# Two graph layers on one core: another order for the second dense layer and the last edge stage, some result rows on VectorE

### Which function is being tuned?

```python
# layer 0: mean of the messages per (end node, type), 16 matrices
agg = segment_sum(x[src], dst * 16 + type) / max(count, 1)
y = relu(einsum('nri,rio->no', agg, W_rel) + x @ W_root + bias)
x1 = layernorm(x + y)
# layer 1: message network on the edges, update network on the nodes
h = relu(concat(x1[src], x1[dst], edge_attr) @ msg_W1 + msg_b1)
aggregated = segment_sum(h @ msg_W2 + msg_b2, dst)
u = relu(concat(x1, aggregated) @ upd_W1 + upd_b1)
updated = u @ upd_W2 + upd_b2
out = layernorm(x1 + (layernorm(x1 + updated) * gamma + beta))
```

### What does the change do?

The transfer of the edge numbers (`late_ids`) moves from SyncE's queue to ScalarE's. Groups are stored twice only once P has begun, up to 84 of them. Twelve instead of 26 or 27 steps of C stand ahead of the rest of L1. The final scale and shift of some groups of L1 (`on_vector`, picked where the planner's ScalarE is ahead of its VectorE) is made by VectorE. The planner's loads change.

```diff
@@ -44,12 +44,19 @@
 
     SORT_STEPS = 7 + 2 * 8
     L0_STEPS, L1_STEPS, C_STEPS = NG + 5, NG + 8, 2 * (NB + 5)
-    KEPT_TWICE = 56
-    C_ALONE = 26
-    LOAD = {"T": (0.1, 1.8, 2.0), "S": (6.6, 0.2, 0.6), "R": (9.0, 0.2, 1.0), "L0": (1.6, 2.9, 2.0), "L1": (3.7, 5.0, 3.8),
-            "P": (1.2, 0.0, 0.6), "J": (0.2, 1.0, 1.0), "B": (3.1, 1.0, 3.0), "A": (0.0, 0.0, 0.0), "C": (3.0, 3.3, 4.9)}
+    KEPT_TWICE = 84
+    C_ALONE = 12
+    C_LAG = 7
+    LOAD = {"T": (0.1, 1.7, 2.2), "S": (6.4, 0.2, 0.8), "R": (9.0, 0.2, 1.0), "L0": (1.8, 2.4, 1.8), "L1": (3.9, 5.2, 3.5),
+            "P": (1.1, 0.0, 0.7), "J": (0.2, 1.0, 1.0), "B": (2.9, 1.0, 3.6), "A": (0.0, 0.0, 0.0), "C": (2.7, 3.4, 4.9)}
+    ON_VECTOR = (0.9, -1.6, 0.0)
     TURN = 5.1
-    t_ready = 3.0
+
+    def puts_until(i):
+
+        return max(0, min(2 * (i - C_ALONE + 1), i - C_LAG))
+
+    t_ready = 9.0
     p_ready = t_ready + TURN * NT + 9.0
     b_ready = p_ready + TURN * NB
     a_ready = b_ready + TURN * NB
@@ -63,7 +70,7 @@
     edge_steps.sort(key=lambda s: s[0])
     for k in range(C_STEPS):
         i = k // 2
-        when = c_ready + TURN * (i + 1 + 2 * max(0, i - C_ALONE)) + (k % 2) * TURN / 2
+        when = c_ready + TURN * (i + 1 + puts_until(i - 1)) + (k % 2) * TURN / 2
         edge_steps.append((when, "C", k))
 
     PLAN = []
@@ -71,12 +78,16 @@
     done = {s: 0 for s in ("T", "S", "R", "L0", "L1", "P", "J", "B", "A", "C")}
     fused, twice, late = [], [], []
     order1 = []
+    on_vector = set()
 
     def emit(stream):
+        load = LOAD[stream]
+        if stream == "L1" and done["L1"] in on_vector:
+            load = [a + b for a, b in zip(load, ON_VECTOR)]
         PLAN.append((stream, done[stream]))
         done[stream] += 1
         for e in range(3):
-            clock[e] += LOAD[stream][e]
+            clock[e] += load[e]
 
     since_run = 0
     at_edge = 0
@@ -87,7 +98,7 @@
         if ready and stream == "P":
             ready = runs_done
         if ready and stream == "C":
-            ready = done["L0"] == L0_STEPS and (done["C"] // 2 <= C_ALONE or done["L1"] == L1_STEPS)
+            ready = done["L0"] == L0_STEPS and (done["C"] // 2 < C_ALONE or done["L1"] == L1_STEPS)
         if ready:
             emit(stream)
             at_edge += 1
@@ -115,6 +126,8 @@
                     left = [f for f in late if f not in order1]
                     g = left[0] if left else None
             if g is not None:
+                if clock[1] > clock[0]:
+                    on_vector.add(next1)
                 order1.append(g)
                 emit("L1")
                 continue
@@ -126,17 +139,18 @@
             if n < NG:
                 if done["P"] and n % 2 == 0 and n < NG - 1:
                     fused.append(n)
-                elif len(twice) < KEPT_TWICE and n < NG - 1:
+                elif len(twice) < KEPT_TWICE and done["P"] and n < NG - 1:
                     twice.append(n)
                 else:
                     late.append(n)
             emit("L0")
             since_run += 1
             continue
-        if at_edge < len(edge_steps):
+        if at_edge < len(edge_steps) and (stream != "C" or done["C"] // 2 < C_ALONE):
             now = edge_steps[at_edge][0]
         else:
             now = c_ready + 1.0
+        assert now > max(clock)
         for e in range(3):
             clock[e] = max(clock[e], now)
     assert sorted(order1) == list(range(NG)) and all(done[s] == n for s, n in (
@@ -395,6 +409,7 @@
         u_x, u_kept, u_stored = sems("u_x", L1X), sems("u_kept", L1R), sems("u_stored", L1X)
         u_v_ps, u_sq, u_root2, u_inv2, u_xb, u_q, u_r, u_stat3, u_root3, u_inv3, u_scaled3, u_o = (
             sem(f"u_{s}") for s in ("v_ps", "sq", "root2", "inv2", "xb", "q", "r", "stat3", "root3", "inv3", "scaled3", "o"))
+        u_ov = sem("u_ov")
 
         p_y = t_x
         assert PY == TX and CK == BE
@@ -410,6 +425,11 @@
         c_sq, c_root2, c_inv2, c_xb, c_q, c_r, c_stat3, c_root3, c_inv3, c_scaled3, c_o = (
             sem(f"c_{s}") for s in ("sq", "root2", "inv2", "xb", "q", "r", "stat3", "root3", "inv3", "scaled3", "o"))
         out_put = sem("out_put")
+
+        def results_written(eng, m):
+
+            after(eng, u_o, len([k for k in range(m + 1) if k not in on_vector]))
+            after(eng, u_ov, len([k for k in range(m + 1) if k in on_vector]))
 
         def after(eng, s, n):
             if n > 0:
@@ -512,7 +532,7 @@
             def store_out(m):
                 if not 0 <= m < NG:
                     return
-                sp.wait_ge(u_o, m + 1)
+                results_written(sp, m)
                 dst, rows = node_rows(out, order1[m])
                 sp.dma_start(dst, flat(ur[m % L1R])[0:rows]).then_inc(u_kept[m % L1R], 16)
 
@@ -581,9 +601,6 @@
                         sp.dma_start(inside[P:TILES], pair_y[0:TILES - P, a, P:2 * P]).then_inc(r_dma, 16)
                         sp.dma_start(linear[a, 0:1].rearrange("(a n) -> a n", a=1), edge_sent[0:1, 0:1]).then_inc(r_dma, 16)
                         sp.dma_start(linear[a, 1 + EP:2 + EP].rearrange("(a n) -> a n", a=1), edge_sent[0:1, 0:1]).then_inc(r_dma, 16)
-                    sp.wait_ge(by_type_id, 1)
-                    late_ids = y_table[0:LATE * GROUP, D + 1:D + 2].rearrange("(t p) d -> p (t d)", p=P)
-                    sp.dma_start(late_ids, id_f[:, 0:4 * LATE], allow_slow_non_contiguous=True).then_inc(t_late, 16)
                 if stage == 1:
                     sp.wait_ge(r_dma, STORED)
                     for w in range(3):
@@ -811,6 +828,7 @@
 
             pool.wait_ge(x1_put, 16 * TILES)
             kept = 0
+            assert puts_until(C_ALONE - 1) == 0
             for i in range(NB):
                 after(pool, turned_ps, turn_use["C", i - CX, 0] + 1 if i >= CX else 0)
                 for j in range(4):
@@ -819,7 +837,7 @@
                 if i == C_ALONE:
                     for s in range(L1R):
                         pool.wait_ge(u_kept[s], 16 * len(range(s, NG, L1R)))
-                while i >= C_ALONE and kept < min(2 * (i - C_ALONE + 1), i - 7):
+                while kept < puts_until(i):
                     pool.wait_ge(c_o, kept + 1)
                     for j in range(4):
                         t = 4 * kept + j
@@ -1232,7 +1250,7 @@
                     after(act, u_inv3, m - 2)
                     root(u_sd3[m % 3][:, :], u_mv[m % 3][:, :, 2]).then_inc(u_root3, 1)
                 m = n - 6
-                if 0 <= m < NG:
+                if 0 <= m < NG and m not in on_vector:
                     act.wait_ge(u_scaled3, m + 1)
                     shift_scale(ur[m % L1R], ur[m % L1R], u_nm3[m % 3], u_rs3[m % 3]).then_inc(u_o, 1)
 
@@ -1293,6 +1311,10 @@
 
             act.wait_ge(c_pool, 5)
             for stream, n in PLAN:
+                if stream == "R" and n == 0:
+                    act.wait_ge(by_type_id, 1)
+                    late_ids = y_table[0:LATE * GROUP, D + 1:D + 2].rearrange("(t p) d -> p (t d)", p=P)
+                    act.dma_start(late_ids, id_f[:, 0:4 * LATE], allow_slow_non_contiguous=True).then_inc(t_late, 16)
                 if stream == "T":
                     if n == 0:
                         act.wait_ge(by_type_src, 1)
@@ -1582,7 +1604,7 @@
                 a, b = n - 5, n - 3
                 if 0 <= a < NG:
                     dve.wait_ge(u_root3, a + 1)
-                    after(dve, u_o, a - 2)
+                    results_written(dve, a - 3)
                     dve.reciprocal(u_rs3[a % 3][:, :], u_sd3[a % 3][:, :]).then_inc(u_inv3, 1)
                 if 0 <= b < NG:
                     dve.wait_ge(u_root2, b + 1)
@@ -1606,6 +1628,13 @@
                     dve.wait_ge(u_r, b + 1)
                     after(dve, u_scaled3, b - 2)
                     two_rows(u_mv[b % 3], ur[b % L1R]).then_inc(u_stat3, 1)
+                m = n - 6
+                if 0 <= m < NG and m in on_vector:
+                    dve.wait_ge(u_scaled3, m + 1)
+                    for t in range(4):
+                        ins = ts(ur[m % L1R][:, t, :], ur[m % L1R][:, t, :], u_rs3[m % 3][:, t:t + 1], u_nm3[m % 3][:, t:t + 1],
+                                 ALU.mult, ALU.add)
+                    ins.then_inc(u_ov, 1)
 
 
             def sum_step(n):
```

### What does the profiler show before the change?

One profiled execution on the slowest core, in us unless ns is written; L12 is line 12 of the kernel. 1 busy time (PEld: TensorE's weight loads), 2 busy tenths in 40 slices (PEclk: granted clock), 3 DMA queues, 4 the chain that ended last, 5 costly groups with the idle time before them and its releaser, 6 DMA issues.

```text
span 2842.7 us, 46156 instructions
## 1 busy us (share of the span) xinstructions
PE 2144.8 (75%) x13002; PEld 1656.1 (58%) x13002; DVE 1681.3 (59%) x5161; ACT 1613.1 (57%) x5535; POOL 1445.3 (51%) x1475
## 2 busy tenths in 40 slices
PE   3125526778998999988888880999988888578785
PEld 1024425556777888876665660777766666356564
DVE  4755734446776777765557770455677777443433
ACT  0012223666775655567779990455599999634344
POOL 3077843307776565677755777533100000277776
PEclk6555566989998999988789995999999999788888
DMA  1026476897565555557764552322133343222331
GB/s 29 8 60 145 122 110 188 278 275 232 171 175 156 161 158 155 165 180 224 224 189 130 162 163 84 84 77 77 51 116 116 119 119 116 76 76 75 84 82 44
DMA packets 263628, 373.43 MB, mean 131 GB/s; under 512 B 58973, under 2 KB 118035, under 8 KB 263374
## 3 DMA queue, kind: packets, MB, share of 16 engines
q1 hardware_dynamic: 218958, 284.19, 32.8%
q0 software_dynamic: 44416, 86.28, 12.0%
HBM read 204.84 MB, written 170.43 MB: 132 GB/s over the span
## 4 chain that ended last, share of the span: by engine, by line
PE 40%; POOL 24%; issue 13%; ACT 12%; DVE 6%; SPq 3%; DMA 2%; POOLq 0%; ACTq 0%; DVEq 0%
POOL store L754 12%; POOL out L757 6%; POOL x_table L757 6%; PE bank L997 6%; PE bank L947 5%; PE bank L975 5%; ACT junk L1210 5%; PE bank L1000 4%; PE bank L951 4%; PE bank L1097 3%; ACT store L1228 2%; ACT store L1145 2%; ACT store L1152 2%; PE bank L1050 2%; PE bank L1054 2%
## 5 line engine op out<-in xcount | busy, mean ns | idle before, releaser
L1145 ACT ACTIVATE store<-bank 128x512 f32<-128x512 f32 (+2 forms) x699 | 407.2, 587 | 828.1 <-PE bank L947 667.0
L947 PE MATMUL bank<-ident,store 128*128 128x128 f32 x2368 | 422.4, 314 | 256.2 <-DMA store<-x_table,src_i 161.0
L947 PEld LDWEIGHTS bank<-ident,store 128*128 128x128 f32 x2368 | 310.6, 160 | 442.1 <-issue 248.6
L757 POOL DMA_INDIRECT out<-rows_all,put_i x196 | 196.3, 1002 | 510.2 <-issue 510.2
L754 POOL DMA_INDIRECT store<-in_x,rows_all x212 | 250.1, 1180 | 288.6 <-PE bank L947 117.3
L975 PE MATMUL bank<-w_root,store 128*128 128x128 f32 x1568 | 249.3, 308 | 164.2 <-ACT store L1145 128.2
L1210 ACT ACTIVATE junk<-bank 128x128 bf16<-128x128 f32 x980 | 257.1, 277 | 195.2 <-PE bank L951 195.2
L1575 DVE SCALAR_TENSOR_TENSOR store<-bank,store 128x512 f32<-128x512 f32 x196 | 135.0, 689 | 342.8 <-PE bank L951 291.0
L975 PEld LDWEIGHTS bank<-w_root,store 128*128 128x128 f32 x1568 | 215.3, 211 | 205.8 <-ACT store L1145 161.7
L1152 ACT ACTIVATE store<-store,u_nm,u_rs 128x128 f32<-128x128 f32 x784 | 320.4, 481 | 0.0
L997 PE MATMUL bank<-u2c,store 128*128 128x128 f32 x1568 | 236.3, 298 | 86.5 <-ACT store L1228 86.5
(11 more groups left out here) (275 smaller groups left out, 4209.0 us busy)
## 6 DMA issues: line engine op xcount, KB each, us to landing
store<-in_x SPq DMA_DIRECT2D x195, 256.0 KB
x_table<-store SPq DMA_DIRECT2D x195, 256.0 KB, 3.7
out<-store SPq DMA_DIRECT2D x195, 256.0 KB, 3.3
store<-linear SPq DMA_DIRECT2D x98, 256.0 KB, 3.5
store<-x_table SPq DMA_DIRECT2D x71, 256.0 KB, 2.9
x_twice<-store SPq DMA_DIRECT2D x56, 256.0 KB, 4.4
store<-x_twice SPq DMA_DIRECT2D x56, 256.0 KB, 2.9
store<-in_L_gnn_W_rel SPq DMA_DIRECT2D x212, 64.0 KB
```

The lines of the kernel that those rows point to most:

```text
L757: pool.indirect_dma_start(table, bass.IndirectOffsetOnAxis(at, 0), src, None, bounds_check=N - 1, oob_is_err=False).then_inc(s, 16)
L947: ins = tr(turn_ps[use % 2][:, j * P:(j + 1) * P], tiles[:, j, :], ident[:, :])
L1145: return act.activation(dst, src, ACT.Copy)
```

### What were the times without the change?

| what | value |
|---|---|
| median of 2 runs | 2855.51 us (2849.92 to 2861.09) |
| profiled execution, its span | 2844.42 us, 2842.7 us |
| busy share TensorE, VectorE, ScalarE, GpSimd | 75%, 59%, 57%, 51% |
| final scale and shift of a group of L1, ScalarE, line 1152 | 4 instructions, 481 ns each |
| groups stored in `x_twice`, loaded from it, loaded from x1's table | 56, 56, 71 |
| puts into x1's table (in the chain) | 1512 to 1770 us |
| C alone, L1 alone, C with puts | 1775 to 2060, 2060 to 2450, 2459 to 2842 us |
| groups of L1 by 1512 us, from there to 1770, from 2060 to 2450 | 65, 44, 87 |

### What was expected?

No single engine was taken to bound the kernel after the sort; its stages have different limits. Savings of 35 + 90 + 52 = 177 us from 2,855 gave 2,678 us, range 2,590 to 2,775.

### Did it help?

Faster: a run takes 6.6% less time than it did.

The changed kernel takes 2666.51 us (median of 2 runs, 2663.61 to 2669.41) against 2855.51 us: 189 us less, a ratio of 0.9338 with a 95% interval of 0.9248 to 0.9428. It is clearly faster.

What follows compares the result with a forecast made beforehand.

Steps and rivals of the forecast that it cites:

- three terms: Savings forecast: 35 us early, 90 us in groups behind the edge steps, 52 us in the last edge stage; sum 177 us.
- The second dense layer: L1 alone: 4.50 us a group falls to 4.0 us with about half the final scale on VectorE; TensorE next limit.
- The groups behind the edge steps: Rest of L1: 75 groups instead of 87, at 4.0 us each, 300 us against 390, 90 us less.
- The last edge stage: C alone at 10.6 us a step, then GpSimd-bound at 1.34 us a transfer: 659 against 607 us, 52 less.
- The early stretch: Early chain: moving the edge numbers off SyncE's queue (39.0 us issue) and x1's copies later takes 35 us off.
- The other side: 39 us issue delays ScalarE, final 37 steps take 16 us each: 592 instead of 480 us, end near 2,830 us.

### Why was the prediction right, and where it was not?

**Main cause.** The kernel is 189 us faster because idle stretches of the engines were filled by another order of the same work. Two measured parts carry most of it. With 26 instead of 12 steps of the last edge stage (C) ahead of the rest of the second dense layer (L1), and nearly all else as changed, the kernel took 2737.6 us, 71 us more than the 2666.5 us of the change. With 56 instead of 44 groups of L1 beside the puts into x1's table, and all else as before, it took 2800.6 us, 55 us less than the kernel before. The change puts 67 groups there. The 11 further ones were not run by themselves, but the traces show what they filled. The time from the first put to C, plus the time from the end of C alone to the end of L1, was 663 us before, 613 with 56 groups and 587 after the change. These two stretches hold 131 groups, and at 4.50 us each that is 590 us, so no gap is left. The early part is less sure: with the second stores of x1 early the kernel took 21 us more and with the edge numbers back on SyncE's queue 12 us more than the change, both with intervals that overlap its own. The final scale on VectorE gave nothing that the runs resolve: 2670.6 us without it.

**The time** was forecast as 2,678 us and came out at 2,666.5, 189 us less against 177 forecast. Between the two profiled executions (175 us) its three terms measured 19 instead of 35 us (up to the first put into x1's table), 76 instead of 90 us (groups of L1 moved beside the puts) and 81 instead of 52 us (C alone and the last stage). That the sum came so near is partly luck: two terms were too large by 30 us together and the third too small by 29.

**The second dense layer** was forecast to go from 4.50 to 4.0 us a group, because ScalarE, busy in 94% of that stretch, would lose half of the final scale. This step failed. A group takes 4.53 us after the change, and with every scale back on ScalarE the kernel took 2670.6 us, the same within its runs. ScalarE is busy in 93% of the stretch with all the scales and in 72% with 84 of 220 scale instructions left to it, at one pace. What sets it is a ring: relu on ScalarE (0.68 us), second product on TensorE (1.16 + 0.89 + 0.33 us), squares on ScalarE (1.15 us), then the next relu, with about 0.3 us of handing over. The scale was never in it. Issuing the relu ahead of the squares brought a group to 4.2 us, which confirms the ring, though the whole kernel then took 2685.3 us. Whether the scale on VectorE pays once the ring is shorter was not run. The page Perfetto Trace Analysis of the Trainium skill says under Identifying the Most-Contended Engine to optimize the engine with the highest occupancy first. In this case the measurement decides against it, as an engine 94% busy was not the limit.

**The groups behind the edge steps** were forecast as 75 instead of 87 and were 64. The prediction took the copies of x1 to fill the time of the puts, and they more than did: 67 groups stand ahead of C where there were 44, and C starts 11 us later than before, 41 us after the last put was issued. The first product of the last step of C alone stands at 2053.6 us in the chain before and at 1907.3 after; 10.6 us behind it the rest of L1 begins. So this rest took 2459.5 - 2064.2 = 395 us before and 2208.4 - 1917.9 = 290 after, 105 us less. The 23 groups cost 29 us where they went (267 us from the first put to C before, 297 after), which leaves 76 us against 90 forecast: more groups than forecast were moved, and they made up for most of the pace that did not come.

**The last edge stage** was forecast at 10.6 us a step alone and 1.34 us a transfer when GpSimd bounds it. Both held: 10.6 us, and 340 transfers in 457 us with gaps of 0.3 us. The 480 us taken for the last stage contained 19 us of slack that were not needed (459 us); C alone (from its first product to the borders just named) and the last stage together went from 282 + 383 = 665 to 125 + 459 = 584 us, 81 us less, where 659 and 607 were forecast, 52 less. The Trainium skill, on the page Perfetto Trace Analysis, section Optimization Strategy, says that a kernel with several regimes may gain from interleaving them. The trace agrees, with TensorE at 86% instead of 71% in the last stage.

**The early stretch** was forecast at 35 us less, out of an issue of 39 us on SyncE's queue where the edge numbers go out, and of waits for the copies of x1. This term was too large. The issue shrank by 15 us, to 23.7: beside it SyncE still waits 15.3 us (14.4 before) for a step of the sort on VectorE, which the edge numbers have no part in. With them back on SyncE's queue the issue was 37.2 us again. The gathers of the sums begin 31 us earlier (638.2 to 606.6 us) and the first put into x1's table 19 us earlier (1514.9 to 1496.2). Single executions differ here by up to 17 us: a kernel with the same early part as the one before began these gathers at 655.0 and these puts at 1527.1 us, and three with the changed early part began the gathers at 598.5 to 605.3. So it can't be told whether any of the gain went again on the way. With the stores early the gathers began at 627.8 us and the puts at 1525.8, with the edge numbers back at 612.5 and 1505.1: the stores seem the larger part.

**The other side**, 16 us for each of the last 37 steps, did not come: they took 459 / 37 = 12.4 us each, the puts at the end included.

### What carries over to other kernels?

Before load is moved off the busiest engine, read one period of the chain in that stretch: if it passes through two engines in turn and the work to be moved isn't a link of it, the move can give nothing, as here at 94% busy. Where each engine runs a fixed order, look for windows in which all of them are idle but one, and ask what stands next in their order; a later place for one stage gave 55 us here by a change of one constant. Work that one queue must do last should have as much of the other engines' work beside it as possible: 14 steps moved beside the puts gave 71 us.

### Not expected of the hardware

The final scale of a 128x128 tile took 337 ns on VectorE and 482 ns on ScalarE. Such instructions overlap with their neighbours: in the window 1950 to 2200 us after the change 136 of them made VectorE busy for 37.3 us and 84 made ScalarE busy for 34.4 us, 0.27 and 0.41 us apiece. So with all four on ScalarE a group costs it 1.64 us and not 4 x 0.48.

GpSimd's pace was steady in the last stage: a transfer every 1.34 us before, 1.33 us with 26 steps of C ahead, 1.34 us after, with TensorE's load beside it between 71% and 86%. It was not steady everywhere: with the relu issued ahead of the squares the 196 puts into x1's table took 272 us, 1.39 us each, against 256 us and 1.31 after the change.
